# Attention values of a head group taken in two blocks instead of four

**Trace summary.** How to read it: one execution, slowest core, us unless ns; L and a number is a source line. 1 busy time by engine, 2 the same in 40 slices (tenths; PEclk the granted TensorE clock), 3 DMA queues, 4 the chain that set the end, 5 groups by cost and what they waited for, 6 DMA issues and landing times.

```text
span 213.0 us, 3426 instructions; the slowest of 8 cores (210.1 to 213.0 us)
## 1 busy us (share of the span) xinstructions
PE 206.4 (97%) x1105; PEld 152.0 (71%) x1107; DVE 151.2 (71%) x409; ACT 142.4 (67%) x271; POOL 100.0 (47%) x130
## 2 busy tenths in 40 slices
PE   6999999999999999999999999999999999999994
PEld 2577788888888888467655446677788888888884
DVE  3768676668576888998999924648758576666681
ACT  2479586776766573699976883467676767776651
POOL 4207669775755825161234352200446755764420
PEclk9999999999999999999999999999999999999999
DMA  3994058965400000000000000710069710000001
GB/s 86 300 249 155 6 125 259 328 189 192 147 0 0 0 0 3 2 2 1 4 1 1 6 2 3 237 59 3 3 56 371 238 30 0 0 0 0 0 3 49
DMA packets 16689, 16.55 MB, mean 78 GB/s; under 512 B 2272, under 2 KB 11040, under 8 KB 16672
## 3 DMA queue, kind: packets, MB, share of 16 engines
q1 hardware_dynamic: 16384, 16.33, 26.4%
q10 hardware_dynamic: 288, 0.01, 0.1%
HBM read 16.01 MB, written 0.29 MB: 77 GB/s over the span
## 4 chain that ended last, share of the span: by engine, by line
PE 80%; DVE 11%; ACT 3%; issue 2%; DMA 2%; POOL 1%; SPq 0%; ACTq 0%
PE psum L1153 20%; PE psum L1155 19%; PE psum L1154 19%; PE psum L1366 5%; PE psum L1340 4%; PE psum L1405 3%; PE psum L1387 2%; DMA x_sb<-in_L_attn_x 2%; PE psum L1291 2%; DVE qt L885 1%; DVE xn L1081 1%; PE psum L1437 1%; PE psum L1417 1%; DVE psum L881 1%; ACT shared L635 1%
## 5 line engine op out<-in xcount | busy, mean ns | idle before, releaser
L881 DVE TENSOR_TENSOR psum<-psum,shared 128x512 f32<-128x512 f32 x62 | 43.1, 698 | 33.3 <-ACT shared L635 33.2
L635 ACT ACTIVATE shared<-psum 128x512 f32<-128x512 f32 x62 | 37.0, 600 | 36.2 <-PE psum L1155 36.2
L1153 PE MATMUL psum<-xt_hi,w_hi 128*128 128x512 f32 x126 | 49.9, 396 | 0.0
L1154 PE MATMUL psum<-xt_lo,w_hi 128*128 128x512 f32 x126 | 49.7, 395 | 0.0
L1155 PE MATMUL psum<-xt_hi,w_lo 128*128 128x512 f32 x126 | 49.7, 395 | 0.0
L491 POOL TENSOR_TENSOR w_lo<-w_raw,w_hi 128x512 fp32r<-128x512 f32 x21 | 27.2, 1297 | 32.3 <-ACT w_hi L678 32.2
L885 DVE TENSOR_TENSOR qt<-psum,qt 128x512 fp32r<-128x512 f32 x62 | 42.2, 680 | 0.2 <-ACT qt L642 0.2
L642 ACT CAST qt<-psum 128x512 fp32r<-128x512 f32 x62 | 36.1, 582 | 0.3 <-DVE psum L881 0.3
L497 POOL TENSOR_TENSOR shared<-shared 128x512 f32<-128x512 f32 x14 | 18.2, 1298 | 23.9 <-DVE shared L921 23.9
L1153 PEld LDWEIGHTS psum<-xt_hi,w_hi 128*128 128x128 f32 x126 | 23.8, 189 | 6.1 <-ACT shared L635 0.4
L491 POOL TENSOR_TENSOR w_lo<-kcat,w_hi 128x512 fp32r<-128x512 f32 x18 | 23.3, 1296 | 9.9 <-ACT w_hi L678 9.9
(11 more groups left out here) (177 smaller groups left out, 292.3 us busy)
## 6 DMA issues: line engine op xcount, KB each, us to landing
shared<-cw_dram SPq DMA_DIRECT2D x16, 256.0 KB, 7.5
w_raw<-in_L_ffn_w_gate SPq DMA_DIRECT2D x8, 256.0 KB, 4.1
w_raw<-in_L_ffn_w_up SPq DMA_DIRECT2D x8, 256.0 KB, 4.9
w_raw<-in_L_ffn_w_down SPq DMA_DIRECT2D x8, 256.0 KB, 6.7
kcat<-in_L_ffn_w_gate SPq DMA_DIRECT2D x6, 256.0 KB, 5.5
kcat<-in_L_ffn_w_up SPq DMA_DIRECT2D x6, 256.0 KB, 5.6
kcat<-in_L_ffn_w_down SPq DMA_DIRECT2D x6, 256.0 KB, 8.0
qt<-mx_t SPq DMA_DIRECT2D x32, 1.0 KB
```

Of the source, the lines that this page charges most:

```text
L635: nc.scalar.activation(s_buf[:, f % 2, :], gate(n, f), ACT.Silu).then_inc(silu_done, 1)
L881: nc.vector.tensor_tensor(up(n, f), up(n, f), s_buf[:, f % 2, :], ALU.mult).then_inc(h_done, 1)
L1153: nc.tensor.matmul(o, a_hi, b_hi, start=start, stop=False)
L1154: nc.tensor.matmul(o, a_hi, b_lo, start=False, stop=False)
```

**Timings so far.**

| what | before |
| --- | --- |
| median of 3 runs | 214.94 us (214.59 to 215.43) |
| the profiled execution | 214.82 us, span of its slowest core 213.0 us |
| spans of the 8 cores | 210.1 to 213.0 us, granted clock 0.998 to 1.000 |
| TensorE (PE) busy | 206.4 us, 97% |
| VectorE (DVE) busy | 151.2 us, 71% |
| ScalarE (ACT) busy | 142.4 us, 67% |
| GpSimd (POOL) busy | 100.0 us, 47% |
| 107 to 115 us: PE, DVE, ACT, POOL busy | 7.79, 7.79, 6.24, 3.39 us |
| 115 to 122 us: PE, DVE, ACT, POOL busy | 6.93, 6.86, 5.25, 3.12 us |

**Reference program.**

```python
logits = std_logits + plucker_bias * plucker_scale[None, :, None, None]
causal = jnp.triu(jnp.ones((T, T), bool), 1)
logits = jnp.where(causal[None, None], -jnp.inf, logits)
attn = jax.nn.softmax(logits, axis=-1)
out = jnp.einsum('bhij,bhjd->bhid', attn, v)
out = jnp.transpose(out, (0, 2, 1, 3)).reshape(B, T, D)
return out @ Wout + bout

# the block: h = 128 channels, T = 512 tokens
x = x + 0.5 * _L0_ffn_ref(_layernorm(x, axis=-1), ...)
x = x + _L0_attn_ref(_layernorm(x, axis=-1), ...)
x = x + 0.5 * _L0_ffn_ref(_layernorm(x, axis=-1), ...)
```

**Patch.** The four blocks of a group stood behind fill 2 of one step (key tile 0) and behind fills 0, 2 and 4 of the next (key tiles 1, 3 and 2). Now tiles 0 and 1 stand behind fill 2 of the first, and tiles 3 and 2 behind fill 2 of the next. For group 0 these are steps 4 and 5, for group 1 steps 6 and 7. The order of the tiles and every matmul stay as they are. ScalarE's copy of the group's outputs stands behind the last block in its own order, and so moves from fill 4 to fill 2.

```diff
         TILES = (0, 1, 3, 2)
         LOGITS = {divmod(FILLS * (p + 2) + 3 + 2 * g, FILLS): (p, g) for p in range(NP) for g in range(3)}
-        VALUES = {(2 * g + 4 + s, i): [(g, jt) for jt in js] for g in range(NG - 2) for s, i, js in ((0, 2, (0,)), (1, 0, (1,)), (1, 2, (3,)), (1, 4, (2,)))}
+        VALUES = {(2 * g + 4 + s, i): [(g, jt) for jt in js] for g in range(NG - 2) for s, i, js in ((0, 2, (0, 1)), (1, 2, (3, 2)))}
```

**Effect.** Change in run time: +0.78%.

| what | before | after |
| --- | --- | --- |
| median of 6 runs each | 215.07 us (214.59 to 215.43) | 216.37 us (215.73 to 220.17) |
| ratio after / before | | 1.0078, 95% interval 1.0054 to 1.0103 |
| the profiled execution, slowest core's span | 214.82, 213.0 us | 215.73, 213.9 us |
| first fill to last values matmul, start to start, 8 cores | 35.68 to 35.73 us | 36.98 to 37.01 us |
| VectorE waited for a fill | 0.8 us in 3 places | 2.3 us in 5 places |

The change makes the kernel slower by 1.3 us by the medians, 1.7 us by the ratio, 1.2 to 2.2 us by its interval. It is read from each core's own trace.

The account below looks back on a forecast made before the run. VectorE's row maxima and TensorE's matmuls were taken as both nearly full, joined by three PSUM banks. 0.78 us from the first stall and about 0.3 us from the second made 1.1 us, so 216.0 us, between 215.0 and 217.0.

Parts of the forecast that it names:

- The main cause: Steps 4 and 6: key tile 1's block, 0.78 us, ahead of the fourth fill leaves VectorE idle about that much each.
- The size of each stall: Steps 4 and 6: VectorE idle about 0.78 us in each, the time of key tile 1's block.
- The first stall: Step 4: VectorE's idle time reaches the fill at 114.95 whole, through a chain on VectorE, and costs 0.78 us.
- The second stall: Step 6: mostly bought back, as 0.78 us of values is already done; about 0.3 us left through step 7's sixth fill.
- Tiles 3 and 2 together cost nothing: Steps 5 and 7: their block, 0.92 us together, is less than the 0.99 us already carried, so no cost.
- VectorE's ring: Three PSUM banks between TensorE and VectorE: a fill waits until the maximum of three fills before has been read.
- The way to no slowdown: Attention: TensorE never truly idles, steps without values block refill the banks, time stays 214.9 us; within 0.5% had chance 0.42.

**Why the prediction was right, and which steps missed.**

The prediction forecast 216.0 us, 1.1 us more than the 214.94 us known then; measured were 216.37 us, within its range of 215.0 to 217.0.

**The main cause, right.** The forecast was that key tiles 0 and 1 in one block are longer than the fills that VectorE still has to read, so that VectorE, the bound of that stretch, runs dry. The trace shows two idle times of VectorE, 0.73 and 0.74 us, where it had about 0.1 us before. With that half of the change alone the stretch from the first fill to the last values matmul rose from 35.7 to 36.9 us, of 37.0 with the whole change. Its chain of waits goes through VectorE and TensorE alone in these steps. With two of ScalarE's three exponentials per head pair halved and VectorE as it was, the change still cost 1.0 us.

**The size of each stall: 0.78 us forecast, 0.65 measured.** The block was put in as the sum of two blocks timed apart, 0.99 and 0.78 us. Together they take 1.64 us, 0.13 less.

**The first stall reaches the end whole: nearly right.** With only the first group of heads changed the stretch rose by 0.5 to 0.6 us.

**The second stall mostly bought back: wrong.** The forecast left 0.3 us of it, as tile 1's 0.78 us of values is already done by then, and let VectorE's lateness tell at the sixth fill of step 7. Measured are about 0.7 us. VectorE, 1.20 us late behind the second stall, already holds up the second and third fills of step 7, and the values behind the third begin 0.98 us late: only 0.2 us is bought back. The sixth fill's weight load does wait for VectorE too (at 121.63, behind 0.29 us of idle time), but the chain doesn't go through it. No late exponential is needed for this: with tiles 0 and 1 together and tiles 3 and 2 apart, the stretch rose by 1.2 us all the same, about 0.7 us more than with the first group alone.

**Tiles 3 and 2 together cost nothing: wrong.** The prediction looked at VectorE's ring only, and there it was right, as no new idle time shows. It left out what else stands behind the block in TensorE's order: the logits of the sixth head pair, whose exponential (1.03 us) and mask (0.42 us) release the next values. This half alone made the stretch 0.45 us longer. In the whole change it adds only about 0.1 us, as VectorE's lateness already delays the same point. For the same reason TensorE did not run without a gap behind step 7, as the prediction had it: logits at 122.78 found it idle for 0.36 us, waiting for an exponential.

**The way to no slowdown, refuted.** It said that the steps without a values block refill the ring. Between the first hole and step 6 only 0.1 us of 0.65 was given back.

That the sum came out so near is partly luck: the first stall was put too high (0.78 for 0.5 to 0.6 us), and what is left of the second (0.3 for about 0.7 us) and the pair of tiles 3 and 2 too low.

What stays open: the ratio's interval reaches to 2.2 us, and the trace shows 1.3 us in this stretch. Ahead of it, where the program is the same, the cores took 90.5 us in the mean before and 90.9 us after, with single cores between 89.2 and 91.7 us in either; behind it 85.5 and 85.3 us. So nothing points to a loss elsewhere, but the spread between cores hides some tenths. How the loss splits between VectorE's lateness through the next fills and the late exponential isn't one number, since the two overlap: 1.2 us and 0.45 us alone, 1.3 together. And whether that exponential is late by its logits or by the copy of the outputs that now stands ahead of it on ScalarE can't be told, as both end within 0.04 us of each other.

**What to carry to other kernels.**

How long a block may stand between two pieces of work for a busy engine is set by what that engine still has in its buffers at that point. Here VectorE had about 1.3 us left to read when the third fill was done (108.10 to 109.41 after the change). A block of 0.99 us and the next fill, 0.39 us, all but fit in that; a block of 1.64 us and the fill, 0.38 us, did not, and VectorE stood idle for the rest. Ask this for every engine that is fed past the block: with VectorE lightened, the same block starved ScalarE and cost 1.5 us in place of 1.3. Merging blocks did save 0.13 us of TensorE time per pair, and it was worth nothing there, so spread side work in the pieces that each buffer covers.

**What was not expected of the hardware.**

- Two values blocks back to back take 1.64 us on TensorE, apart 0.99 and 0.78 us; tiles 3 and 2 together take 0.79 us, apart 0.35 and 0.57 us. Either merge saves 0.13 us.
- The third fill of step 7 shows 0.44 us in the chain when a semaphore releases it. Where TensorE ran into it without a wait, the chain's row for it and a matmul of the fill ahead of it (x2) is 0.17 us, as the chain counts only what goes beyond the piece before. A weight load is 0.18 to 0.19 us in both traces.
- Making the bound engine light did not make the kernel indifferent to the order: with 128 columns per maximum VectorE waited 9.8 us for fills already in the old order, against 0.8 us at full width, and the loss went to ScalarE and grew from 1.3 to 1.5 us.
